# Halving the columns of the small products of a pipelined attention kernel, one half a beat

### What is the reference?

```python
xn = layernorm(x)
q, k, v = heads(xn @ Wq + bq), heads(xn @ Wk + bk), heads(xn @ Wv + bv)
output = merge(softmax(q @ k.T * SCALE) @ v) @ Wo + bo                 # "own" attention
rq = heads(output @ Wrq + brq)
rk, rv = heads(past @ Wrk + brk), heads(past @ Wrv + brv)              # two past states
rctx = merge(softmax(rq @ rk.T * SCALE) @ rv).mean(over the two states)  # "past" attention
gate = sigmoid([output, rctx] @ Wg + bg)
s = output * (1 - gate) + rctx * gate
h = silu(xn @ w_gate.T) * (xn @ w_up.T)                                # 384 hidden, in three blocks
g = silu(h @ w_down.T)
return x + s * g
```

### Which lines change?

Every small product but the transpositions is cut into two halves of its columns (256 of 512; for v, two of the four row blocks). In the two steady slots each half has a beat of its own, so that 31 of 32 beats have an entry in the table; in the first and last slots both halves stand in the beat that held the whole. Each eviction and VectorE step is made per half; in a beat with two halves both are first made by TensorE, and then emptied. The product v moves from the odd slot to the even one. On GpSimd, "xn" (normalising x) and the splitting of maxima now stand ahead of "split rq", the splitting of the past states' queries; on the sync engine "store g" moves to the end of the even slot.

```diff
+COLUMN_PARTS = {"q": 2, "k": 2, "v": 2, "o": 2, "rq": 2, "gate": 2, "ffn gate": 2, "ffn up": 2, "ffn y": 2}
+
+def in_parts(name, i):
+    kind, _, n = name.rpartition(" ")
+    if not n.isdigit():
+        kind, n = name, 0
+    parts = COLUMN_PARTS.get(kind, 0)
+    return [(f"{kind} {int(n) * parts + p}", i) for p in range(parts)] if parts else [(name, i)]
...
 def odd_slot(i):
-    small = {0: ("xnT", i + 1), 3: ("q", i + 1), 4: ("k", i + 1), 5: ("max own 1", i), 7: ("ffn gate 0", i + 1),
-             8: ("ffn up 0", i + 1), 10: ("ffn gate 1", i + 1), 11: ("gate", i - 2), 13: ("max past 0", i - 1),
-             14: ("v", i + 1)}
+    small = {0: [("xnT", i + 1)], 1: [("q 0", i + 1)], 2: [("q 1", i + 1)], 3: [("k 0", i + 1)], 4: [("k 1", i + 1)],
+             5: [("max own 1", i)], 6: [("ffn gate 0", i + 1)], 7: [("ffn gate 1", i + 1)], 8: [("ffn up 0", i + 1)],
+             9: [("ffn up 1", i + 1)], 10: [("ffn gate 2", i + 1)], 11: [("gate 0", i - 2)], 12: [("ffn gate 3", i + 1)],
+             13: [("max past 0", i - 1)], 14: [("gate 1", i - 2)], 15: [("ffn up 2", i + 1)]}
...
 def even_slot(i):
-    small = {0: ("ffn up 1", i + 1), 2: ("ffn gate 2", i + 1), 3: ("ffn up 2", i + 1), 5: ("max past 1", i - 1), 7: ("o", i),
-             8: ("ffn y", i + 1), 10: ("rq", i), 12: ("max own 0", i + 1)}
-    pool = [("max past 1", i - 1), ("norm own", i), ("split rq", i), ("max own 0", i + 1), ("xn", i + 2)]
+    small = {0: [("ffn up 3", i + 1)], 1: [("ffn gate 4", i + 1)], 2: [("ffn gate 5", i + 1)], 3: [("ffn up 4", i + 1)],
+             4: [("ffn up 5", i + 1)], 5: [("max past 1", i - 1)], 6: [("ffn y 0", i + 1)], 7: [("o 0", i)],
+             8: [("o 1", i)], 9: [("rq 0", i)], 10: [("rq 1", i)], 11: [("ffn y 1", i + 1)],
+             12: [("max own 0", i + 1)], 13: [("v 0", i + 1)], 14: [("v 1", i + 1)]}
+    pool = [("max past 1", i - 1), ("norm own", i), ("xn", i + 2), ("max own 0", i + 1), ("split rq", i)]
...
-            ("max past 1", i - 1), ("keep past 1", i - 1), ("sums past 0", i - 1), ("store g", i + 1), ("turn past 0", i - 1),
-            ("keep past 2", i - 1), ("max own 0", i + 1), ("stack rq", i)]
+            ("max past 1", i - 1), ("keep past 1", i - 1), ("sums past 0", i - 1), ("turn past 0", i - 1),
+            ("keep past 2", i - 1), ("max own 0", i + 1), ("stack rq", i), ("store g", i + 1)]
...
-                    nc.tensor.matmul(Z[:], Wg_own, oT[o_buffer(i)][:], start=True, stop=False)
-                    last = nc.tensor.matmul(Z[:], Wg_past, rT[:], start=False, stop=True)
+                    nc.tensor.matmul(Zc, Wg_own, oT[o_buffer(i)][:, columns], start=True, stop=False)
+                    last = nc.tensor.matmul(Zc, Wg_past, rT[:, columns], start=False, stop=True)
...
-                        last = nc.tensor.matmul(Z[:], wffn[:, 2, b * 128:(b + 1) * 128], hT[:, b, :],
+                        last = nc.tensor.matmul(Zc, wffn[:, 2, b * 128:(b + 1) * 128], hT[:, b, columns],
                                                 start=(b == 0), stop=(b == NB - 1))
...
-                        if b in slot.small:
-                            name, i = slot.small[b]
-                            small_task(name, i, before)
+                        for name, i in slot.small.get(b, ()):
+
+                            small_task(name, i, None if before and before == part_before(name, i, slot.small[b]) else before)
                             before = (name, i)
...
-                    nc.scalar.activation(tanh_f[:], Z[:], ACT.Tanh, scale=2.0 if kind == "ffn y" else 0.5).then_inc(tanh_done[kind], 1)
+                    nc.scalar.activation(tanh_f[:, columns], Zc, ACT.Tanh, scale=2.0 if kind == "ffn y" else 0.5).then_inc(tanh_done[kind], 1)
...
-                    nc.vector.scalar_tensor_tensor(out=tanh_f[:], in0=tanh_f[:], scalar=1.0, in1=Z[:],
+                    nc.vector.scalar_tensor_tensor(out=tanh_f[:, columns], in0=tanh_f[:, columns], scalar=1.0, in1=Z[:, columns],
                                                    op0=ALU.add, op1=ALU.mult).then_inc(emptied[kind], 1)
```

More of the change, by code:

```diff
@@ L197, in first_slots @@
                       (2, {0: "ffn up 1", 2: "ffn gate 2", 3: "ffn up 2", 4: "ffn y", 8: "v", 13: "max own 0"})),
-             listed(("max own 1", 1), ("norm own", 0), ("xn", 3), ("split rq", 0), ("max own 0", 2)),
+             listed(("max own 1", 1), ("norm own", 0), ("xn", 3), ("max own 0", 2), ("split rq", 0)),
              listed(("keep own 1", 0), ("sums own", 0), ("turn own", 0), ("max own 1", 1), ("store g", 2), ("keep own 0", 1),
@@ L203, in first_slots @@
                       (2, {5: "max own 1"}), (3, {2: "xnT", 3: "q", 4: "k", 11: "v", **ffn(12, 14)})),
-             listed(("max own 1", 2), ("split q", 3), ("norm own", 1), ("split k", 3), ("split rq", 1), ("max past 0", 0)),
+             listed(("max own 1", 2), ("split q", 3), ("norm own", 1), ("split k", 3), ("max past 0", 0), ("split rq", 1)),
              listed(("keep own 1", 1), ("sums own", 1), ("turn own", 1), ("max own 1", 2), ("stack q", 3), ("stack k", 3),
@@ L209, in first_slots @@
                       (3, {2: "ffn gate 1", 3: "ffn up 1", 9: "ffn gate 2", 10: "ffn up 2"}), (1, {13: "max past 0"})),
-             listed(("max past 1", 0), ("norm own", 2), ("split rq", 2), ("max past 0", 1), ("xn", 4)),
+             listed(("max past 1", 0), ("norm own", 2), ("max past 0", 1), ("split rq", 2), ("xn", 4)),
              listed(("keep own 1", 2), ("sums own", 2), ("load late", 0), ("turn own", 2), ("keep past 0", 0), ("max past 1", 0),
@@ L229, in last_slots @@
              numbered((L - 3, {5: "max past 1"}), (L - 2, {11: "o", 14: "rq"}),
-                      (L - 1, {0: "ffn up 1", 2: "ffn gate 2", 3: "ffn up 2", 13: "max own 0"}),
-                      (L, {4: "xnT", 7: "q", 8: "k", 9: "v"})),
+                      (L - 1, {1: "v", 2: "ffn gate 2", 3: "ffn up 2", 13: "max own 0"}),
+                      (L, {4: "xnT", 7: "q", 8: "k", 9: "v"})) | {0: [("ffn up 3", L - 1)]},
              listed(("xn", L), ("max past 1", L - 3), ("norm own", L - 2), ("split q", L), ("split k", L), ("max own 0", L - 1)),
@@ L245, in last_slots @@
              numbered((L - 1, {8: "o", 11: "rq"}), (L, {5: "max own 1", 7: "ffn y"}), (L - 2, {13: "max past 0"})),
-             listed(("max own 1", L), ("norm own", L - 1), ("split rq", L - 1), ("max past 0", L - 2)),
+             listed(("max own 1", L), ("norm own", L - 1), ("max past 0", L - 2), ("split rq", L - 1)),
              listed(("keep own 1", L - 1), ("sums own", L - 1), ("store out", L - 3), ("turn own", L - 1), ("max own 1", L),
@@ L251, in last_slots @@
              numbered((L, {8: "o", 11: "rq"}), (L - 1, {13: "max past 0"}), (L - 2, {5: "max past 1"})),
-             listed(("max past 1", L - 2), ("norm own", L), ("split rq", L), ("max past 0", L - 1)),
+             listed(("max past 1", L - 2), ("norm own", L), ("max past 0", L - 1), ("split rq", L)),
              listed(("keep own 1", L), ("sums own", L), ("turn own", L), ("keep past 0", L - 2), ("max past 1", L - 2),
@@ L401, in build @@
         emptied = {}
-        TIMES = {"max own": 2, "max past": 2, "ctx own": 2, "ctx past": 4, "ffn gate": NB, "ffn up": NB}
+        TIMES = COLUMN_PARTS | {"max own": 2, "max past": 2, "ffn gate": 2 * NB, "ffn up": 2 * NB}
         for n in ("past T", "past k", "past v", "bias", "xnT", "q", "k", "v", "max own", "max past", "ctx own", "ctx past",
@@ L447, in kept, with part_before, last_part, columns_of @@
             return sum(1 if k == "own" else 2 for k in before) + n // 2 + 1
+        def part_before(name, i, beat):
+            k = beat.index((name, i))
+            return beat[k - 1] if k and order(beat[k - 1][0])[0] == order(name)[0] and beat[k - 1][1] == i else None
+        def last_part(name, i, beat):
+            return max(nth(other, i) for other, j in beat if order(other)[0] == order(name)[0] and j == i)
+        def columns_of(kind, n):
+            parts = COLUMN_PARTS.get(kind, 1)
+            width = S // parts
+            return slice(n % parts * width, (n % parts + 1) * width)
         def rT_made(e, i):
@@ L469, in gate_product @@
             e.wait_ge(mix_done, (2 * i + 2))
-            e.wait_ge(emptied["gate"], (i + 1))
+            e.wait_ge(emptied["gate"], 2 * i + 2)
             ops.tensor_tensor(diff, tanh_g[:], diff, ALU.mult).then_inc(gated_steps, 1)
@@ L541, in task @@
                 elif name == "store g":
-                    sp.wait_ge(emptied["ffn y"], (i + 1))
+                    sp.wait_ge(emptied["ffn y"], 2 * i + 2)
                     dst = g_d[i:i + 1]
@@ L640, in small_task @@
                 done = filled[kind]
-                first = i == 0
+                first, columns = i == 0, columns_of(kind, n)
+                Zc = Z[:, columns]
                 if kind == "past k" or kind == "past v":
@@ L667, in small_task @@
                 elif kind == "gate":
+                    pe.wait_ge(emptied["o"], 2 * i + 2)
```

(82 more changed lines are left out.)

22 lines of the change are left out of this document (11 added, 11 removed).

### Where does the old version spend its time?

The page is one execution under the profiler, slowest core; times in us unless marked ns, Lnnn a source line. Parts: engine busy times, 40 slices in busy tenths (PEclk is TensorE's granted clock), DMA queues, the critical chain, the costliest instruction groups (busy, mean ns, idle before and its releaser), DMA issues.

```text
span 1641.3 us, 26114 instructions
## 1 busy us (share of the span) xinstructions
PE 1465.5 (89%) x9168; PEld 485.5 (30%) x9168; DVE 1383.0 (84%) x2249; ACT 1242.0 (76%) x2409; POOL 472.7 (29%) x674
## 2 busy tenths in 40 slices
PE   8998988999998998999999988898999989888886
PEld 6422222222222222222222222222222222222221
DVE  7888898888888888888988889888888888788881
ACT  3577887877878787787878778787777878677876
POOL 3313213313414133330523414133231452111122
PEclk9999999999999999999999999999999999899999
DMA  5232323323224133331322324223241333112210
GB/s 133 67 73 67 89 70 89 88 69 92 70 72 122 52 84 85 88 88 63 96 74 83 81 69 107 69 83 86 74 102 57 84 91 102 54 43 69 83 64 34
DMA packets 94208, 129.94 MB, mean 79 GB/s; under 512 B 21632, under 2 KB 37120, under 8 KB 94080
## 3 DMA queue, kind: packets, MB, share of 16 engines
q1 hardware_dynamic: 94080, 128.30, 28.7%
HBM read 39.72 MB, written 34.01 MB: 45 GB/s over the span
## 4 chain that ended last, share of the span: by engine, by line
PE 68%; DVE 25%; issue 3%; ACT 1%; SPq 1%; DMA 1%; POOL 0%; DVEq 0%; ACTq 0%; POOLq 0%
PE MX L738 25%; PE CT L777 24%; DVE top_past L923 11%; DVE top_own L923 10%; PE Z L713 3%; PE Z L715 3%; PE Z L718 3%; DVE hT L965 2%; DVE tanh_f L961 2%; PE SC L760 1%; PE Z L710 1%; SPq L496 1%; PE Z L694 1%; ACT probs L822 1%; PE Z L691 1%
## 5 line engine op out<-in xcount | busy, mean ns | idle before, releaser
L822 ACT ACTIVATE probs<-SC 128x512 f32<-128x512 f32 x2024 | 1086.9, 601 | 281.9 <-PE SC L760 277.1
L923 DVE TENSOR_REDUCE top_past<-MX 128x2 f32<-128x512 f32 x1024 | 647.4, 685 | 107.8 <-PE MX L738 101.6
L923 DVE TENSOR_REDUCE top_own<-MX 128x1 f32<-128x512 f32 x1000 | 628.4, 683 | 106.2 <-PE MX L738 96.8
L738 PE MATMUL MX<-stack_k,stack_q 32*128 32x512 f32 x1000 | 319.2, 494 | 68.0 <-DVE top_own L923 64.0
L738 PE MATMUL MX<-stack_rk,stack_rq 32*128 32x512 f32 x960 | 299.3, 502 | 49.8 <-DVE top_past L923 44.4
L760 PE MATMUL SC<-stack_q,stack_k 32*128 32x512 f32 x1024 | 316.4, 496 | 2.0 <-DMA stack_q<-topT_own 2.0
L760 PE MATMUL SC<-stack_rq,stack_rk 32*128 32x512 f32 x960 | 314.9, 501 | 0.0
L777 PE MATMUL CT<-probs,past_values 128*32 128x512 f32 x2048 | 280.9, 621 | 6.3 <-ACT probs L822 6.1
L777 PE MATMUL CT<-probs,values 128*32 128x512 f32 x2048 | 274.5, 608 | 0.0
L738 PEld LDWEIGHTS MX<-stack_k,stack_q 32*128 32x128 f32 x1000 | 124.6, 182 | 412.1 <-DVE top_own L923 353.9
L738 PEld LDWEIGHTS MX<-stack_rk,stack_rq 32*128 32x128 f32 x960 | 112.9, 184 | 408.1 <-DVE top_past L923 355.0
(11 more groups left out here) (134 smaller groups left out, 1133.5 us busy)
## 6 DMA issues: line engine op xcount, KB each, us to landing
u_d<-U SPq DMA_DIRECT2D x92, 256.0 KB, 2.7
stack_q<-parts_q SPq DMA_DIRECT2D x64, 256.0 KB, 4.6
stack_k<-parts_k SPq DMA_DIRECT2D x64, 256.0 KB, 4.8
stack_rq<-parts_rq SPq DMA_DIRECT2D x60, 256.0 KB, 4.7
ctx_past<-u_d SPq DMA_DIRECT2D x60, 128.0 KB
inv_past<-inv_d SPq DMA_DIRECT2D x60, 128.0 KB
x_in<-x SPq DMA_DIRECT2D x16, 256.0 KB, 3.8
g_d<-g_new SPq DMA_DIRECT2D x16, 256.0 KB, 2.4
```

The costliest lines, as they stand in the source:

```text
L738: nc.tensor.matmul((MX[BANK[n]] if wide is None else (MX + SC)[wide])[:], qs[rows, group, st * 128:(st + 1) * 128], ks[rows, group, :], st ...
L822: nc.scalar.activation(probs[:, beat % PBUF, u, :], (SC[BANK[n]] if wide is None else all_banks[wide])[:], ACT.Exp, scale=SCALE).then_inc( ...
L923: nc.vector.tensor_reduce(top[kind][:, half, u, :, c, st], (MX[BANK[n]] if maxima_bank(s, n) is None else (MX + SC)[maxima_bank(s, n)])[:] ...
```

### How long did it take before?

| | |
|---|---|
| span of the profiled execution | 1641.3 us (that execution's own time 1644.39 us) |
| TensorE (PE) busy | 1465.5 us, 89% |
| VectorE (DVE) busy | 1383.0 us, 84% |
| ScalarE (ACT) busy | 1242.0 us, 76% |
| GpSimd (POOL) busy | 472.7 us, 29% |
| chain that ended last | PE 68%, DVE 25%, issue 3% |
| one steady pair of slots (32 beats, 700.51 to 799.71 us) | 99.2 us |
| its beats without a product, most of them | 2.71 us |
| its beats with q, k, o, rq, v or "ffn gate 0" | 2.92 to 2.95 us |
| its beats with "ffn up 0", "ffn up 2" | 3.59 us each |
| its beat with "gate" (two matmuls of fp32) | 4.44 us |
| its beat with "ffn y" (three matmuls of fp32) | 4.63 us |

### What was predicted before the run?

Each steady beat ends with the later of TensorE and VectorE. Net gains of about 3.7 us a pair, 37 over ten pairs, plus 2 and minus 3 elsewhere, gave 1643.8 - 36 = 1608 us, range 1590 to 1630.

### Did it help?

Change in run time: -4.2%.

The changed kernel takes 1572.51 us, the median of four runs (1570.53 to 1573.11), against 1641.62 us for the kernel before in the same comparison (1639.23 to 1644.76): a ratio of 0.9576, 95% interval 0.9553 to 0.9598.

The account below looks back on a forecast made before the run.

Parts of the forecast that it names:

- TensorE's bursts were spread over beats that VectorE bounds: Steady slots: whole-product beats take 2.93 us on TensorE; half a product needs about 2.4, hidden under VectorE's 2.71.
- The terms for q, k, v, o, rq, the gate and "ffn y": Per steady pair: q, k, v, o, rq give back 0.22 us each, together 1.1; gate and "ffn y" together 1.3.
- the term for the six feed-forward products: Twelve half beats in the steady pair lose the 0.62 us waits for VectorE and the 3.6 us beats: about 2 us.
- the deductions of 0.7 us a pair: Per steady pair: VectorE's seven split steps add 0.4 us, ScalarE's costlier evictions give back 0.3 us.
- the start and the end: Outside the steady pairs: about 2 us gained in the last slots, about 3 lost where both halves share a beat.
- The way to the slower side: Waits for Z stay whole, fourteen beats grow 0.5 us each: a pair loses 5.5 against 3.7; about 1662 us; slower 0.07.

### Why the prediction had the direction right and the size wrong

A beat here is the time from the start of one group of value products to the next, and a steady pair is one odd and one even slot, 32 beats. The prediction was 1608 us, 36 less than before, eight times in ten between 1590 and 1630; 1572.51 us were measured, 69 less than the 1641.62 us of the kernel before.

**The main cause is that TensorE's bursts were spread over beats that VectorE bounds.** The prediction said so, and it held. A beat with a whole product of 512 columns lasted 2.93 us because TensorE needed 1.06 us for it, an empty one 2.71 us because VectorE had four maxima to take; with a half product TensorE's work fits under VectorE's, and the beat lasts 2.71 us or little more. In stretches without a clock change a steady pair of slots went from 97.67 to 92.12 us, 5.55 us less, ten times: 55.5 of the 70.3 us by which the two traces differ. With both halves of each product put back into one beat the kernel took 1650.3 us against 1640.9 for the kernel before. That kernel still has the smaller pieces, GpSimd's new order and the moved store, so none of these gives anything by itself. With GpSimd's old order in the steady even slots alone the changed kernel took 1571.63 us, its pairs 92.1 us.

**The terms for q, k, v, o, rq, the gate and "ffn y" were right.** The prediction gave them 1.1 and 1.3 us a pair, 2.4 together. With only these in halves the kernel took 1610.52 us and its pairs without a fall of the clock 95.4 us, which is 2.3 less than 97.67. The move of v to the even slot is in these 2.3 us and was not run alone.

**The first step that failed is the term for the six feed-forward products: it was too small.** The prediction gave them about 2 us a pair; making them whole again costs 3.25, so 12.5 us over ten pairs were missing. It forgot how far a VectorE step of its own reaches. The same cut that halves the product halves VectorE's step: its next operation starts 0.33 us later instead of 0.60. This shortens the wait for Z, the one bank that all small products fill, from 0.62 us to 0.28 or 0.36, also for another product that follows (of 4.44 us for the gate's beat, 0.35 went this way; 3.25 with the gate in halves, 3.60 with the feed-forward products whole). It also shortens the second beat of the even slot, in which VectorE has such a step of its own beside the maxima: 3.67 us empty with a whole step, 3.30 in the changed kernel with a half step and half a product, and 3.31 when it was left empty with a half step.

| Beat of the steady pair | before, us | feed-forward products whole, the rest in halves, us | all in halves, us |
|---|---|---|---|
| beat with the wait behind the first feed-forward step | 3.59 | 3.59 | 2.89 |
| the beat after it | 3.06 | 3.07 | 2.79 |
| the gate, or its first half | 4.44 | 3.60 | 3.25 |
| second beat of the even slot | 3.67 | 3.65 | 3.30 |
| "ffn up 2", or the beat in its place | 3.58 | 3.59 | 2.82 |
| whole pair, no fall of the clock | 97.67 | 95.4 | 92.12 |

**The second is the deductions of 0.7 us a pair, which did not come.** The prediction took 0.4 us off for VectorE's seven split steps and 0.3 for ScalarE's. The unit costs were right (0.33 us for a half step; 386 ns for a tanh of 256 columns), but the measured terms, 2.3 and 3.25 us, make up the whole 5.55 without them. What the runs show is that the doubled fixed costs come out of slack when a half has a beat of its own, and count when both halves share one: 0.6 us a pair with the halves together. This fits the 3.8 us lost ahead of the steady pairs, where both halves do stand in one beat; the kernel with the halves together lost 3.2 us there.

**A step that was missing: TensorE's clock.** The prediction put it at nothing: it took the clock as given, and worked from a pair of 99.2 us that held a fall of 1.5 us. In six of the ten pairs of the kernel before the granted clock fell from 1.0 to 0.5, from 2.4 to 1.2 GHz, behind the second beat of the even slot. There TensorE had no product and VectorE a whole step, the beat lasted 3.7 us, and TensorE idled for 0.54 and 0.69 us in it. Each fall lengthened its pair by 1.5 to 2.7 us, together 14.3 us, and another in the last slots about 5. The changed kernel has no fall in its steady pairs. The Trainium skill, "TensorE: Matmul & The Clock Gate", section "What's actually happening", says that the throttled state is the default and that activity releases it. This trace is in line with that but does not test it: the clock was at 0.5 in 754 to 756 us, shortly behind a window in which TensorE was busy for 1.15 of 2 us, but it stayed at 1.0 behind 702 to 704 us, where TensorE was busy for 1.10.

That this beat is what lets the clock fall was tested on the kernel before, by moving one whole product into it: in the trace no fall in ten pairs, 968.3 us instead of 991.0 for them, and 1617.61 us in all. The move takes the idle time out of the beat and puts a large product in; which of the two the clock answers to is not separated. Had the clock behaved as before, the changed kernel would have taken some 1572 + 19 = 1591 us, just inside the range; this sum is worked out, not measured.

**The sum again.** Of the 70.3 us between the traces the prediction had 36. The pairs without a fall gave 18.5 us more than its 37 (12.5 for the feed-forward products, 7 for the deductions, 1 less for the others), the falls that went gave 14.3 and 5.4, and the start and the end cost 4.8 instead of 1: 36 + 18.5 + 19.7 - 3.8 = 70.4.

**The way to the slower side did not happen.** It would have kept the 0.62 us wait behind tanh and VectorE's step whole in some fourteen beats, for 1662 us. The wait is there, but in the steady pair of the changed kernel it is 0.27 to 0.36 us behind a feed-forward step, 0.35 and 0.41 behind "ffn y", and most such beats still last 2.8 to 2.9 us.

**What stays open.** Why the clock falls behind this beat in some pairs and not in others: with the feed-forward products whole the same beat, 3.65 us with the same idle times, was followed by a fall in only two of ten pairs. At the start of the odd slot of the kernel before, 0.90 us of idle time in one beat and 0.54 in the next were never followed by one. And an empty beat in the same place with half a step of VectorE (3.31 us, idle 0.15 and 0.73 us) was followed by none in the trace, though one of that kernel's four runs, without a trace, took 1578.9 us at a mean clock of 0.987 where the others took 1569.4 to 1572.2 at 0.992 to 0.995. These runs tell neither how idle TensorE must be, nor what else decides.

### What carries over to other kernels?

Where two engines take turns at setting the length of a beat, write out the length of each beat from the trace, and cut what makes the long ones into pieces that fit under the other engine's time. Here cutting paid only with the pieces in different beats: the same halves in one beat made this kernel 0.5% slower. Count the step of the engine that empties the bank as well as the burst, and look through the granted clock of the kernel before in narrow windows, for a mean clock of 0.98 hid 14 us of falls here, and a single moved product took them out of the trace.

### What did the runs show of the hardware?

The granted clock of the kernel before fell in the midst of dense work: with no idle time of TensorE over 0.69 us in the beat ahead, and TensorE busy for 91% of the steady part. The Trainium skill, "TensorE: Matmul & The Clock Gate", section "HAM oscillation — how this bites in real kernels", describes falls behind waits for transfers that leave the engine idle in one long gap; the falls in the steady pairs here had no such gap: two short ones, 0.54 and 0.69 us in one beat, came before them. The same fall then starves the engines behind: in the 2 us window at clock 0.50 TensorE was busy throughout and VectorE for 0.41 us.

A half step of VectorE on 256 columns shows as 0.41 us but advances its queue by 0.33, a whole one as 0.68 and 0.60, so two halves cost the queue only 0.06 us more than one whole.
